# A decoder block with a selective scan: the context's transfer in two pieces, and sixteen all-ones products more ahead of the scans' first steps

## The chip, the cores and the metric

One Trainium2 chip, 8 cores, one program on each, one batch element a core. No core talks to another; all of them read from the same memory. The metric is the device time in microseconds (us) of the slowest core, as the median of several runs. The runs of the kernel before gave 207.16, 208.07 and 209.03 us, so a difference of about 1% is what can be told from no change here.

## The reference, cut to what matters

Two decoder layers on x (8, 256, 256) with a context (8, 256, 192). The first mixer is a selective scan in both directions over the 256 positions, with 512 inner channels and 16 states; then come cross attention to the context, a linear layer with ternary weights, a latent attention with 8 heads, a second cross attention and a low rank feed forward.

```
x = x + mamba(layernorm(x))                      # the part that matters here
    xz = in_proj(x); x, z = split(xz)
    for each direction:
        x = silu(causal_conv(x)); dtr, B, C = x_proj(x)
        delta = softplus(dt_proj(dtr)); A = -exp(A_log)
        h[l] = exp(delta[l] * A) * h[l-1] + delta[l] * B[l] * x[l]     # 16 states
        y[l] = sum over states of h[l] * C[l],  + x * D,  * silu(z)
x = x + cross_attention(layernorm(x), layernorm(context))
x = x + ternary_linear(layernorm(x)) ; + latent_attention ; + cross_attention(context, ...) ; + ffn
```

The normalised context (its mean and its reciprocal deviation, per position) is needed by both cross attentions, and the kernel works it out while it scans.

## The kernel before, in words

**Stages.** Loads, layernorm, in_proj, convolutions, projections (to about 25 us on the slowest core), 32 scan steps (to about 115 us), then the rest, a chain of products, norms and softmaxes (to the end). One scan step is one state of one direction, all 512 channels by 256 positions laid out as a tile of 128 x 1024. Steps 0 to 15 go forward, 16 to 31 backward.

**One step k on the engines.** There is no scheduler; each engine runs its own list in the order of the code and waits on semaphores.

- ScalarE makes the decay, four `exp` of 128x255 (L670), and in some steps also the injected term delta*B*x (L646, recorded at L601). It may run up to four steps ahead (`DBUF = 4`).
- GpSimd (POOL) makes the injected term of the other steps with two tensor_scalar of 128x512 (L452; the very first one in four of 128x256, L439) and reads out the state of the steps that VectorE doesn't: state times C, one tensor_tensor of 128x1024 whose two inputs lie in SBUF (L464). In its list there also stand, in step 3 and in step 5, a tensor_tensor of 128x512 that makes delta*x for the backward scans (L434), and behind the second one the context's variance and reciprocal root (L481, L483).
- TensorE turns the injected term into PSUM with eight transposes (`injected`, L1011, from `inject_step`), sums the read-outs with eight more (`summed`, L1030), lays out a row of C for VectorE's read-outs (`c_row`, L999), and does spare jobs named in `SPARE_JOBS` (L354) at given steps. "qb" in step 9 is the first that needs weights of the context's group; its wait on `context_in` is L941.
- VectorE runs the scan of 128x1024 (L1514, `scan_part`), and the read-outs of steps 2, 6, 10 and 14 (L1539). Its list puts the context's statistics between scans: after scan 3 and read-out 2 it waits for `context_in` (L1551) and does two batch-norm statistics (L1553); after scan 4 two aggregates (L1557) and a tensor_scalar of 128x2 that scales a weight column, called g_sc (L1558); after scan 7 and read-out 6 a scalar_tensor_tensor of 128x2, c_shift (L1561). ScalarE waits for c_shift ahead of the decay of step 9 (L658) and normalises the context then (L660).

The order of VectorE around the change is so: scan 3, read-out 2, wait for context, statistics (L1553), scan 4, aggregates (L1557), g_sc (L1558), scan 5, scan 6, scan 7. The order of GpSimd in the same stretch: injected term 6 (L452), read-out 3 (L464), read-out 4 (L464, waits for scan 4), delta*x second half (L434), L481, L483, injected term 8 (L452).

**Transfers.** SyncE issues all of them on one queue. Behind `xdbl_saved` it stores C to a scratch tensor, reads it back broadcast to all partitions in three pieces (L386), and then issues the context's group (2517 KB: 42 constant columns, the context itself, and nine weights, as one transfer, L388), the layers' group (4072 KB, L389), the rows (L390) and the mask (L391).

**Keeping TensorE's clock up.** `keep_warm(n, bank)` (L848) issues n products of an all-ones tile, 128x256 in bf16, into a bank that nobody reads. The code has 26 ahead of all work, 3 behind the first transposes, 12 ahead of the injection of step 2 (L1065) and more later. The first injection (step 0) is done in two halves, four transposes each (L1048 to L1051), as GpSimd gives the first term in two halves and VectorE scans step 0 in two halves.

Of the kernel before, what the change touches and what calls it, by code (L numbers as in the profile page):

```python
# [23 lines left out]
T = SEQ // P  # L24
# [32 lines left out]
DC = 192  # L57
# [13 lines left out]
for _name, _n in (("ln2_g", 2), ("ln2_b", 2), ("lnx_g", 2), ("lnx_b", 2), ("ln1_g", 2), ("ln1_b", 2), ("lnl_g", 2),  # L71
# [3 lines left out]
NLCOLS = sum(n for _, n in COLS.values())  # L75
# [8 lines left out]
IN_X, XP = 2 * DIN, CH * XD  # L84
CONTEXT = (("lcols", (P, NLCOLS)), ("ctx", (P, T, DC)), ("wk0", (P, 2, E0)), ("wv0", (P, 2, E0)), ("wq0", (P, 2, E0)),
           ("wq0t", (P, 2, DM)), ("wo0", (P, 2, DM)), ("wkv1", (P, 2, 2 * DM)), ("out_w", (P, CH, DM)))
LAYERS = (("wf", (P, 2, DM)), ("w_dq", (P, 2, LAT)), ("w_kv", (P, 2, LAT + ROPE)),
          ("uq_t", (DK, NH, LAT + 1)), ("uk_t", (DK, NH, LAT + 1)), ("uv_t", (DK, NH, LAT)), ("w_o", (DK, NH, DM)),
          ("fold_q", (P, NH, P)), ("wq1", (P, 2, DM)), ("wlkv1", (P, 2, 2 * DM)), ("wo1", (P, 2, DM)),
          ("u1", (P, 2, 2 * LR)), ("v1w", (P, FF // 2)), ("u2", (P, FF // P, LR)), ("v2w", (P, DM)))  # L90
GROUPS = {"head": HEAD, "inproj": INPROJ, "proj": PROJ, "context": CONTEXT, "layers": LAYERS}

# [8 lines left out]
def group_columns(group):  # L101
    return sum(columns(shape) for _, shape in GROUPS[group])
# [49 lines left out]
def chunks(ap):  # L152
# [1 line left out]
    return ap.rearrange("p (c l) -> p c l", c=CH)  # L154


SEMAPHORES = """x_in head_in in_x_in in_z_in proj_in_0 proj_in_1 context_in layers_in rows_in mask_in
    c_rows_0 c_rows_1 c_rows_2 c_stored out_stored b1_split b1_turned b1_saved
    consts pads diag_ready a_exped a_ready
    m_moments m_var m_rstd m_normed m_turned norm_t_saved  # L160
# [14 lines left out]
def decoder_kernel(nc, dram):  # L175
    with ExitStack() as stack:
        def sb(name, shape, dt=F32):
            return stack.enter_context(nc.sbuf_tensor(name, shape, dt))

        s = {n: stack.enter_context(nc.semaphore(n)) for n in SEMAPHORES}  # L180
        region = {g: sb(f"{g}_sb", [P, group_columns(g)]) for g in GROUPS}
# [123 lines left out]
        CB, SPARE = BK[6], BK[7]  # L305
# [38 lines left out]
        def half(ap, h):  # L344
            return ap[:, h * BANK:(h + 1) * BANK]
# [14 lines left out]
        def job(name):  # L360
            return JOBS.index(name)
# [3 lines left out]
        @block.sync  # L365
        def _(sp):
            sp.dma_start(x_sb[:, :, :], dram["x"].rearrange("p (t d) -> p t d", t=T)).then_inc(s["x_in"], 16)
            sp.dma_start(region["head"][:, :], dram["head"]).then_inc(s["head_in"], 16)
            sp.dma_start(region["inproj"][:, 0:IN_X], dram["inproj"][:, 0:IN_X]).then_inc(s["in_x_in"], 16)

            sp.wait_ge(s["in_x_in"], 16)
            sp.dma_start(region["inproj"][:, IN_X:2 * IN_X], dram["inproj"][:, IN_X:2 * IN_X]).then_inc(s["in_z_in"], 16)
            for d in range(2):
                for lo, n in ((d * XP, XP), (2 * XP + d * DIN, DIN)):
                    sp.dma_start(region["proj"][:, lo:lo + n], dram["proj"][:, lo:lo + n]).then_inc(s[f"proj_in_{d}"], 16)
            for d in range(2):

                sp.wait_ge(s["xdbl_saved"], d + 1)
                sp.dma_start(c_dram[d], xdbl[RANK + NSTATE:RANK + NSTATE + NPOOL, d, :]).then_inc(s["c_stored"], 16)
                sp.wait_ge(s["c_stored"], 16 * (d + 1))  # L380
                for g, (lo, hi) in enumerate(C_GROUPS):
                    src = c_dram[d:d + 1, lo:hi, :].partition_broadcast(P).rearrange("p a n l -> p (a n) l")
                    if d:

                        sp.wait_ge(s["read_pool"], hi)
                    sp.dma_start(c_rows[:, lo:hi, :], src).then_inc(c_in[g], 16)  # L386
                if d == 0:
                    sp.dma_start(region["context"][:, :], dram["context"]).then_inc(s["context_in"], 16)  # L388
                    sp.dma_start(region["layers"][:, :], dram["layers"]).then_inc(s["layers_in"], 16)  # L389
                    sp.dma_start(rows[:, :], dram["rows"].partition_broadcast(P).rearrange("p a n -> p (a n)")).then_inc(s["rows_in"], 16)  # L390
                    sp.dma_start(mask_u8[:, :], dram["mask"]).then_inc(s["mask_in"], 16)  # L391
            for t in range(T):
                sp.wait_ge(s["x_added"], 5 * T + t + 1)
                sp.dma_start(dram["out"].rearrange("p (t d) -> p t d", t=T)[:, t, :], x_sb[:, t, :]).then_inc(s["out_stored"], 16)
            sp.wait_ge(s["out_stored"], 16 * T)
# [432 lines left out]
        def _(pe):  # L828
# [19 lines left out]
            def keep_warm(n, bank):  # L848

                for _ in range(n):  # L850
                    pe.matmul(bank[:, 0:SEQ], spin[:, 0:P], spin, start=True, stop=True, skip_group_check=True)  # L851
# [48 lines left out]
            def b_turned(d):  # L900

                pe.wait_ge(s["xdbl_saved"], d + 1)
                if d:
                    pe.wait_ge(s["bt_saved"], d)
                for t in range(T):
                    at = (d * T + t) * 2 * NSTATE
                    last = pe.transpose(SPARE[:, at:at + 2 * NSTATE], xdbl[RANK:RANK + 2 * NSTATE, d, t * P:(t + 1) * P],
                                        ident[RANK:RANK + 2 * NSTATE, RANK:RANK + 2 * NSTATE])
                last.then_inc(s["bt_mm"], 1)
# [25 lines left out]
            def spare_begins(name):  # L935
                k = job(name)

                if k:
                    pe.wait_ge(s["spare_saved"], k)
                if name == "qb":  # L940
                    pe.wait_ge(s["context_in"], 16)  # L941
                elif name == "c_turn":
                    pe.wait_ge(s["c_normed"], T)
                elif name in ("du_0", "du_1"):
                    pe.wait_ge(s["du_ready"], 2 + ("du_0", "du_1").index(name) + 1)
                elif name == "ternary":
                    pe.wait_ge(s["abs_done"], 1)

            def spare_whole(name):
                spare_begins(name)  # L950
                if name == "c_turn":
                    last = turn_rows((SPARE, SPARE), c_norm, DC)
                elif name in ("du_0", "du_1"):
                    last = du_turn(1, ("du_0", "du_1").index(name), SPARE)
                elif name == "qb":

                    for e in range(2):
                        for c in range(2):
                            pe.matmul(SPARE[:, e * DH:(e + 1) * DH], wq0[:, c, e * P:(e + 1) * P], col("ln1_b", c).broadcast_to([P, DH]), start=c == 0, stop=c == 1)
                    for hh in range(2):  # L960
                        last = pe.matmul(SPARE[hh * QROW:(hh + 1) * QROW, 2 * DH:3 * DH], ident[:, 0:QROW], col("bkv").broadcast_to([P, DH]), start=True, stop=True)
                elif name == "ternary":
                    last = pe.matmul(CB[:, 0:1], ones[:, :], scales[:, 0:1], start=True, stop=True)
                last.then_inc(s["spare_mm"], 1)
# [37 lines left out]
            def du_turn(d, h, bank):  # L1002
                for t in range(T):
                    for i in range(2):
                        last = pe.transpose(bank[:, t * 2 * P + i * P:t * 2 * P + (i + 1) * P], chunks(du[d])[:, 2 * h + i, t * P:(t + 1) * P], ident[:, :])
                return last

            def injected(step, lo, hi):
                for c in range(lo, hi):
                    for t in range(T):  # L1010
                        last = pe.transpose(INJECT[step % 2][:, c * SEQ + t * P:c * SEQ + (t + 1) * P],  # L1011
                                            inject[:, step % INJ, t * DIN + c * P:t * DIN + (c + 1) * P], ident[:, :])
                last.then_inc(s["injected"], 1)
# [30 lines left out]
            for h in range(2):  # L1044
                pe.wait_ge(s["du_ready"], h + 1)
                du_turn(0, h, half(D[0], h)).then_inc(s["du_turned"], 1)
            b_turned(1)
            for h in range(2):  # L1048
                pe.wait_ge(s["inject_pool"], h + 1)
                pe.wait_ge(s["du_t_saved"], 2)  # L1050
                injected(0, 2 * h, 2 * h + 2)  # L1051

            def y_begins():
                for t in range(T):

                    pe.matmul(half(Y, t), spin[:, 0::2], spin.unsqueeze(1).broadcast_to([P, 2, SEQ]), start=True, stop=False, skip_group_check=True)
# [852 lines left out]
```

## Time and profile before

| | us |
|---|---|
| three runs, median (lowest, highest) | 208.07 (207.16, 209.03) |
| the profiled execution, its own time | 206.52 |
| span of its slowest core (core 2) | 204.7 |
| spans of the eight cores | 202.2 to 204.7 |
| TensorE busy on core 2 | 186.4 (91%) |
| VectorE busy on core 2 | 149.6 (73%) |
| ScalarE busy on core 2 | 132.2 (65%) |
| GpSimd busy on core 2 | 115.3 (56%) |

A span runs from a core's first instruction to its last, and 1.8 us of the execution's own time lie around the slowest one. "Busy" counts the time in which an engine has an instruction under way. The eight cores run the same program; where the same instruction comes later on one core than on another, something of the data's arrival, of a clock or of a contention was different there, and such differences can be read by putting the cores side by side. All times in rows are from each core's own start.

### The profile page before, as it was taken

The numbers are of one execution on the slowest core, as the hardware profiler recorded it, in microseconds if no ns is written. First come the engines' busy times: TensorE is split into PE (matmuls) and PEld (weight loads), VectorE is DVE, ScalarE is ACT, GpSimd is POOL, SyncE is SP. The second block draws the span as 40 slices with busy tenths as digits, with TensorE's granted clock in tenths as the row PEclk, the third lists the DMA queues.
The fourth block names the chain that finished last, engine by engine and source line by source line (L and its number), as shares of the span: only waits on it lengthen the run. The fifth ranks groups of instructions, "written<-read, shape, count | busy, mean of one in ns | idle before, by whom it ended". The sixth has DMA issues, their size and how long they took to land.

```text
span 204.7 us, 3513 instructions; the slowest of 8 cores (202.2 to 204.7 us)
## 1 busy us (share of the span) xinstructions
PE 186.4 (91%) x1289; PEld 144.8 (71%) x1289; DVE 149.6 (73%) x231; ACT 132.2 (65%) x323; POOL 115.3 (56%) x130
## 2 busy tenths in 40 slices
PE   7889869948999999999999999999879999989994
PEld 5646657946999788788988786676555578466573
DVE  3294569999689999999999648963796445585522
ACT  3556799990599999999988023354487234584171
POOL 1596099999299999999999841400233020062020
PEclk9999999995799999999999999999999999999999
DMA  5470999997120004000000000000000000000001
GB/s 146 113 208 12 216 274 342 332 337 230 52 102 3 0 0 157 2 0 3 0 0 3 0 0 0 0 5 0 0 0 3 2 0 0 3 0 0 3 0 51
DMA packets 2802, 13.30 MB, mean 65 GB/s; under 512 B 330, under 2 KB 994, under 8 KB 2530
## 3 DMA queue, kind: packets, MB, share of 16 engines
q1 hardware_dynamic: 2786, 13.09, 21.3%
q8 instruction: 10, 0.16, 0.3%
q14 instruction: 6, 0.05, 0.1%
HBM read 12.80 MB, written 0.29 MB: 64 GB/s over the span
## 4 chain that ended last, share of the span: by engine, by line
PE 59%; DVE 10%; ACT 5%; issue 1%; DVEq 0%; ACTq 0%
PE ps L1030 12%; PE ps L1011 12%; PE ps L1245 3%; PE ps L999 2%; PE ps L971 2%; PE ps L1320 2%; ACT delta_region L722 2%; PE ps L1367 2%; PE ps L1103 2%; DVE state L1514 2%; DVE stats_sb L1599 2%; PE ps L1258 1%; DVE x_sb L1615 1%; DVE negm L1690 1%; ACT b_region L722 1%
## 5 line engine op out<-in xcount | busy, mean ns | idle before, releaser
L464 POOL TENSOR_TENSOR ro_region<-state,b_region 128x1024 f32<-128x1024 f32 x20 | 47.3, 2375 | 0.3 <-PE ps L1030 0.3
L1011 PE MATMUL ps<-head_sb,inject 128*128 128x128 f32 x256 | 35.3, 282 | 6.7 <-DVE state L1514 4.6
L670 ACT ACTIVATE soft_region<-delta_region,a_neg 128x255 f32<-128x255 f32 x96 | 40.2, 507 | 0.0
L1011 PEld LDWEIGHTS ps<-head_sb,inject 128*128 128x128 f32 x256 | 29.8, 146 | 10.6 <-ACT inject L601 4.2
L1514 DVE TENSOR_TENSOR_SCAN state<-soft_region,ps 128x1024 f32<-128x1024 f32 x16 | 35.8, 2272 | 0.8 <-PE ps L1011 0.7
L1030 PE MATMUL ps<-head_sb,ro_region 128*128 128x128 f32 x256 | 34.2, 279 | 0.0
L1030 PEld LDWEIGHTS ps<-head_sb,ro_region 128*128 128x128 f32 x256 | 29.2, 144 | 3.0 <-issue 2.0
L506 POOL TENSOR_TENSOR x_sb<-x_sb,rows 128x512 f32<-128x512 f32 x4 | 5.2, 1295 | 33.4 <-DVE ro_region L1592 19.2
L452 POOL TENSOR_SCALAR inject<-inproj_sb,bt 128x512 f32<-128x512 f32 x34 | 23.2, 701 | 0.1
L1514 DVE TENSOR_TENSOR_SCAN state<-b_region,ps 128x1024 f32<-128x1024 f32 (+1 forms) x9 | 18.2, 2037 | 2.0 <-PE ps L1011 1.2
L601 ACT ACTIVATE inject<-inproj_sb,bt 128x512 f32<-128x512 f32 x28 | 18.7, 721 | 0.0
L1514 DVE TENSOR_TENSOR_SCAN soft_region<-soft_region,ps 128x1024 f32<-128x1024 f32 x8 | 18.2, 2270 | 0.6 <-ACT soft_region L670 0.3
L851 PE MATMUL ps<-ones 128*128 128x256 bf16 x92 | 14.0, 308 | 1.0 <-POOL eps_c L402 1.0
L670 ACT ACTIVATE b_region<-delta_region,a_neg 128x255 f32<-128x255 f32 x32 | 13.6, 507 | 0.0
L689 ACT ACTIVATE var_sb<-moments_sb,eps_c 128x1 f32<-128x1 f32 x10 | 2.9, 294 | 16.5 <-DVE moments_sb L1601 16.5
L851 PEld LDWEIGHTS ps<-ones 128*128 128x128 bf16 x92 | 9.9, 111 | 4.6 <-POOL eps_c L402 1.0
L464 POOL TENSOR_TENSOR ro_region<-soft_region,b_region 128x1024 f32<-128x1024 f32 x4 | 9.6, 2389 | 4.8 <-PE ps L1030 4.8
L542 POOL TENSOR_SCALAR delta_region<-delta_region,rinv_sb 128x512 f32<-128x512 f32 x4 | 2.7, 695 | 13.7 <-DVE rinv_sb L1718 13.7
L722 ACT ACTIVATE delta_region<-ps,negm 128x256 f32<-128x256 f32 x16 | 7.4, 481 | 3.5 <-DVE negm L1704 3.4
L1477 DVE SCALAR_TENSOR_TENSOR xc_region<-ps,head_sb,xc_region 128x256 f32<-128x256 f32 x18 | 7.2, 475 | 2.8 <-ACT xc_region L558 2.8
L1245 PE MATMUL ps<-head_sb,delta_region 128*128 128x128 f32 x48 | 7.4, 284 | 1.8 <-DVE delta_region L1738 0.9
L1245 PEld LDWEIGHTS ps<-head_sb,delta_region 128*128 128x128 f32 x48 | 5.1, 141 | 4.5 <-DVE delta_region L1738 1.8
(285 smaller groups left out, 355.7 us busy)
## 6 DMA issues: line engine op xcount, KB each, us to landing
layers_sb<-layers_dram SPq DMA_DIRECT2D x1, 4072.0 KB, 29.5
context_sb<-context_dram SPq DMA_DIRECT2D x1, 2517.0 KB, 17.0
b_region<-c_scratch SPq DMA_DIRECT2D x2, 768.0 KB, 6.8
inproj_sb<-inproj_dram SPq DMA_DIRECT2D x2, 512.0 KB, 5.4
b_region<-c_scratch SPq DMA_DIRECT2D x2, 512.0 KB, 4.6
proj_sb<-proj_dram SPq DMA_DIRECT2D x2, 256.0 KB, 6.1
b_region<-c_scratch SPq DMA_DIRECT2D x2, 256.0 KB, 4.6
rows<-rows_dram SPq DMA_DIRECT2D x1, 512.0 KB, 29.6
```

The lines of the kernel that those rows point to most:

```text
L452: last = pool.tensor_scalar(inject[:, step % INJ, :].rearrange("p (t e) -> p t e", t=T)[:, t, :], du_t[d][:, t, :], bt[:, d, t, n:n + 1], ...
L464: pool.tensor_tensor(chunks(readout[:, step % RO, :]), chunks(state[step % HBUF]), c_rows[:, n:n + 1, :].broadcast_to([P, CH, SEQ]), ALU.m ...
L506: pool.tensor_tensor(x_sb[:, :, :], x_sb[:, :, :], row(name).unsqueeze(1).broadcast_to([P, T, DM]), ALU.add).then_inc(s["x_biased"], 1)
L601: return act.activation(dst, src, ACT.Copy, scale=scale)
L670: last = act.activation(chunks(decay[step % DBUF])[:, c, lo:hi], chunks(delta[d])[:, c, lo:hi], ACT.Exp, scale=a_neg[:, d, at:at + 1])
L722: act.activation(pexp_of(quad)[:, r * keys:(r + 1) * keys], sp[:, r * keys:(r + 1) * keys], ACT.Exp, scale=scale, bias=negm_of(quad)[:, r: ...
L851: pe.matmul(bank[:, 0:SEQ], spin[:, 0:P], spin, start=True, stop=True, skip_group_check=True)
L1011: last = pe.transpose(INJECT[step % 2][:, c * SEQ + t * P:c * SEQ + (t + 1) * P], inject[:, step % INJ, t * DIN + c * P:t * DIN + (c + 1) ...
L1030: last = pe.matmul(half(Y, t)[:, c * P:(c + 1) * P], chunks(readout[:, step % RO, :])[:, c, t * P:(t + 1) * P], ident[:, :], start=False, ...
L1245: last = pe.transpose(turned_in(quad)[:, at:at + P], pexp_of(quad)[:, r * keys + kc * P:r * keys + (kc + 1) * P], ident[:, :])
L1477: dve.scalar_tensor_tensor(out=xc[d][:, c, :], in0=xpad[c][:, at:at + SEQ], scalar=tap, in1=xc[d][:, c, :], op0=ALU.mult, op1=ALU.add).the ...
L1514: dve.tensor_tensor_scan(state[step % HBUF][:, lo:hi][:, way], decay[step % DBUF][:, lo:hi][:, way], INJECT[step % 2][:, lo:hi][:, way], 0 ...
```

## The change

The context's group is loaded by two transfers: first the 42 columns and the context (426 columns of 4 bytes a partition, 218 KB), which raise `context_in`, then the weights (the other 2299 KB), which raise a new semaphore. The wait of the job "qb" takes both. VectorE's wait for the statistics stays on `context_in`. TensorE gets sixteen all-ones products more: 8 behind the second transpose of B, 3 behind the first half of injection 0, 5 behind the second half (`keep_warm(3 + 2 * h, CB)`).

```diff
+IN_C = NLCOLS + T * DC
...
-                    sp.dma_start(region["context"][:, :], dram["context"]).then_inc(s["context_in"], 16)
+                    sp.dma_start(region["context"][:, 0:IN_C], dram["context"][:, 0:IN_C]).then_inc(s["context_in"], 16)
+                    sp.dma_start(region["context"][:, IN_C:], dram["context"][:, IN_C:]).then_inc(s["context_w_in"], 16)
                     sp.dma_start(region["layers"][:, :], dram["layers"]).then_inc(s["layers_in"], 16)
...
                 if name == "qb":
                     pe.wait_ge(s["context_in"], 16)
+                    pe.wait_ge(s["context_w_in"], 16)
...
             b_turned(1)
+            keep_warm(8, CB)
             for h in range(2):
                 pe.wait_ge(s["inject_pool"], h + 1)
                 pe.wait_ge(s["du_t_saved"], 2)
                 injected(0, 2 * h, 2 * h + 2)
+                keep_warm(3 + 2 * h, CB)
```

## Rows read from the trace of the kernel before

**Rows 1.** Cores view: span and mean granted TensorE clock of each core.

```profile
core 0: 203.6 us, clock 1.000
...
core 2: 204.7 us, clock 0.983
...
core 4: 204.6 us, clock 1.000
...
core 7: 203.8 us, clock 0.992
```

**Rows 2.** Chain that ended last, core 0, 20 to 60 us: start, us, what.

```profile
22.01 18.69 DMA context_sb<-context_dram
```

**Rows 3.** Timeline of VectorE, core 4: start, us, instruction, [idle before, releaser].

```profile
41.77 0.62 DVE L1553 BATCH_NORM_STATS2 c_stats_sb<-context_sb 128x6 f32<-128x192 f32 x2 [2.45 <-DMA context_sb<-context_dram]
...
44.64 0.14 DVE L1558 TENSOR_SCALAR g_sc<-context_sb 128x2 f32<-128x2 f32 x1
44.68 4.46 DVE L1514 TENSOR_TENSOR_SCAN state<-soft_region,ps 128x1024 f32<-128x1024 f32 x2
```

**Rows 4.** Timeline of VectorE, core 5, at 31 us.

```profile
31.54 4.64 DVE L1514 TENSOR_TENSOR_SCAN state<-soft_region,ps 128x1024 f32<-128x1024 f32 x2 [1.02 <-PE ps L1011]
```

**Rows 5.** Windows of core 5 and then core 2; last columns: clock, DMA share, GB/s.

```profile
29.00:30.00 1.00, 0.73 (x4) 0.54 (x4) 0.91 (x2) 1.00 (x3) 1.00 (x2) 0.50 1.05 288
...
50.00:51.00 1.00, 1.00 (x5) 1.00 (x6) 1.00 (x1) 0.00 (x0) 0.70 (x2) 0.50 0.67 237
```

**Rows 6.** Timeline of VectorE, core 2, 38 to 49 us.

```profile
38.16 2.27 DVE L1514 TENSOR_TENSOR_SCAN state<-b_region,ps 128x1024 f32<-128x1024 f32 x1
...
40.48 4.06 DVE L1558 TENSOR_SCALAR g_sc<-context_sb 128x2 f32<-128x2 f32 x1
44.45 4.45 DVE L1514 TENSOR_TENSOR_SCAN state<-soft_region,ps 128x1024 f32<-128x1024 f32 x2
```

**Rows 7.** Timeline of GpSimd, core 2, 38 to 45 us.

```profile
38.55 2.42 POOL L464 TENSOR_TENSOR ro_region<-soft_region,b_region 128x1024 f32<-128x1024 f32 x1
40.88 2.42 POOL L464 TENSOR_TENSOR ro_region<-state,b_region 128x1024 f32<-128x1024 f32 x1
43.20 1.32 POOL L434 TENSOR_TENSOR delta_region<-delta_region,xc_region 128x512 f32<-128x512 f32 x1
44.61 0.19 POOL L481 TENSOR_SCALAR c_var_sb<-c_moments_sb 128x2 f32<-128x2 f32 x1
```

**Rows 8.** Timeline of VectorE, core 0: scan 5, then c_shift.

```profile
43.62 4.45 DVE L1514 TENSOR_TENSOR_SCAN state<-soft_region,ps 128x1024 f32<-128x1024 f32 x2
...
51.29 0.81 DVE L1561 SCALAR_TENSOR_TENSOR c_shift<-c_moments_sb,c_rstd_sb 128x2 f32<-128x2 f32 x1
```

**Rows 9.** Timeline of GpSimd, core 0, 49 to 54 us.

```profile
49.71 2.38 POOL L464 TENSOR_TENSOR ro_region<-state,b_region 128x1024 f32<-128x1024 f32 x1
52.06 1.36 POOL L452 TENSOR_SCALAR inject<-inproj_sb,bt 128x512 f32<-128x512 f32 x2
```

**Rows 10.** Timeline of VectorE, core 7: scans 5 and 6.

```profile
43.95 4.46 DVE L1514 TENSOR_TENSOR_SCAN state<-soft_region,ps 128x1024 f32<-128x1024 f32 x2
```

**Rows 11.** Timeline of GpSimd, core 4 and then core 7: read-out 3.

```profile
40.17 2.38 POOL L464 TENSOR_TENSOR ro_region<-soft_region,b_region 128x1024 f32<-128x1024 f32 x1
...
40.32 2.37 POOL L464 TENSOR_TENSOR ro_region<-soft_region,b_region 128x1024 f32<-128x1024 f32 x1
```

**Rows 12.** Timeline of TensorE, core 2, 24 to 31 us.

```profile
24.98 0.30 PE L907 MATMUL ps<-head_sb,xdbl 32*128 32x32 f32 x2
...
26.50 0.66 PE L1011 MATMUL ps<-head_sb,inject 128*128 128x128 f32 x4 [1.22 <-POOL inject L439]
...
27.41 0.66 PE L1011 MATMUL ps<-head_sb,inject 128*128 128x128 f32 x4 [0.26 <-POOL inject L439]
...
28.75 1.09 PE L1011 MATMUL ps<-head_sb,inject 128*128 128x128 f32 x8 [0.69 <-POOL inject L452]
...
29.68 1.47 PE L851 MATMUL ps<-ones 128*128 128x256 bf16 x12
```

More of the change, by code:

```diff
@@ L154, in chunks @@
     return ap.rearrange("p (c l) -> p c l", c=CH)
-SEMAPHORES = """x_in head_in in_x_in in_z_in proj_in_0 proj_in_1 context_in layers_in rows_in mask_in
+SEMAPHORES = """x_in head_in in_x_in in_z_in proj_in_0 proj_in_1 context_in context_w_in layers_in rows_in mask_in
     c_rows_0 c_rows_1 c_rows_2 c_stored out_stored b1_split b1_turned b1_saved
```

## The prediction

> **What bounds the kernel now.** I read the cores view first, then for each core the chain of waits, the timeline and the windows of clock between 20 and 60 us, as both edits act there. The spans differ by 2.5 us though the programs are the same [rows 1], so the question is where a core loses or wins those.
>
> The reader is to see three patterns. On cores 0, 1 and 4 VectorE waits for the context ahead of its statistics: 2.45 us on core 4 [rows 3], and on core 0 the transfer, 18.69 us from issue to landing, is itself in the chain [rows 2]. TensorE's clock stays up there. On cores 3, 5, 6 and 7 TensorE's granted clock falls to half, that is to 1.2 GHz, just ahead of or in the injections of steps 0 to 2 [rows 5], after a stretch in which TensorE mostly waited for GpSimd, and VectorE loses about 1 us (core 5, [rows 4]) and up to 1.7 us (cores 3 and 7) waiting for a transpose. These cores then hardly wait for the context, as they come to it late. Core 2 has neither: no early fall of the clock, no wait for the context. And core 2 is the slowest.
>
> What it has instead is g_sc, a tensor_scalar of two columns, that takes 4.06 us [rows 6] where it takes 0.14 on core 4 [rows 3]. It ends at 40.48 + 4.06 = 44.54. GpSimd runs three tensor_tensor without a gap from 38.55 to 43.20 + 1.32 = 44.52 [rows 7]. The second case of the kind: c_shift on core 0 ends at 51.29 + 0.81 = 52.10, and GpSimd's read-out ends at 49.71 + 2.38 = 52.09, where a tensor_scalar follows it [rows 8, 9]. The same coincidence within 0.02 us holds for c_shift on the other six cores 1 and 3 to 7, while on core 2, where GpSimd is idle at that point, c_shift takes 0.15. So I read both as one thing: a small VectorE instruction on SBUF can't start while GpSimd runs a tensor_tensor on SBUF, and it gets in when GpSimd's run of tensor_tensor ends. The scans and read-outs of VectorE, which take one input from PSUM, show nothing of it.
>
> Which cores are hit is a race. g_sc stands behind scan 4. GpSimd's read-out 4 needs scan 4 too. If GpSimd still runs read-out 3 when scan 4 ends, it goes on to read-out 4 and L434 without a pause, and g_sc is locked out for all of it: core 2, g_sc's start at 40.48 against read-out 3's end at 38.55 + 2.42 = 40.97, a lead of 0.5 us [rows 6, 7]. If scan 4 ends later than read-out 3, both are released together, g_sc slips in 0.02 us ahead and pays 0.14. That is what the wait for the context and the fall of the clock did for the seven other cores.
>
> From scan 5 on all cores are alike: span less start of scan 5 is 203.6 - 43.62 = 160.0 (core 0), 204.6 - 44.68 = 159.9 (core 4), 203.8 - 43.95 = 159.9 (core 7), and 204.7 - 44.45 = 160.25 on core 2 [rows 1, 3, 6, 8, 10]. The four others give 159.9 as well. So a core's span is the start of its scan 5 plus 159.9, and the sum can be made there.
>
> **The change part by part.**
>
> *The transfer in two.* The first piece is 218 KB of 2517. It stands behind the same transfers as before. The whole takes 16.6 to 19.6 us from issue, and 2299 of its 2517 KB now come behind the first piece, so that lands far ahead of scan 3's end; its ends are no wait and, if it gained nothing, today's. The wait goes from 2.45, 2.29 and 1.57 us to 0 on cores 4, 1 and 0, and from at most 0.2 elsewhere. SyncE issues one transfer more, 0.4 to 0.8 us by its issue rows, ahead of the layers' group, the rows, the mask and the second store of C. The layers are needed behind the scans, and the store's read-back waits until about 50 us in any case, so I put this at 0, with 0 to 0.5 us as ends. The weights' wait is in front of "qb" in step 9 (59 us on core 2), with the later injections and sums queued behind it on TensorE; the weights land at about 41, so 0, and there are over 15 us of cover.
>
> *The sixteen products.* Twelve of them take 1.47 us on core 2, so one costs at most 0.12 us. The 8 go behind L907, 24.98 + 0.30 = 25.28: to 26.24, and injection 0 starts at 26.50. The 3 follow four transposes, 26.50 + 0.66 + 0.36 = 27.52 against 27.41 for the second half: 0.1 us late at most, and less, as the 0.66 holds the last transpose's way to PSUM, which the next product doesn't wait for. VectorE is in the scan of the first half by then, which hides it. The 5: 27.52 + 0.66 + 0.60 = 28.78 against 28.75 for injection 1, the same bound [rows 12]. All lie in waits for GpSimd, so they cost 0 to 0.1; if the cover were gone, 16 x 0.12 = 1.9 us, and at half the clock twice that. What they bring: TensorE is busy through 25 to 29 us, and the early fall of the clock goes on cores 3, 5, 6 and 7 (1.0 to 1.7 us of VectorE's time). I think that likely but can't show it, as the same idle pattern on cores 0, 1, 2 and 4 brought no fall; its ends are 0 and 1.7.
>
> *What is late next.* With both delays gone every core arrives at g_sc as core 2 does: VectorE's list has no wait left that holds it, and GpSimd's list has no gap from injection 0 to the end of read-out 3 on any core (its read-out 3 starts 13.0 us after its first injected term on all cores). The lead of 0.5 us becomes theirs too: without its wait, core 4's scan 4 would end at 44.6 - 2.45 = 42.1, and read-out 3 ends at 40.17 + 2.38 = 42.55 [rows 3, 11]. Then g_sc waits until read-out 4 and L434 are done, 44.52 - 38.55 = 5.97 us after read-out 3's start [rows 7]. Core 4: 40.17 + 5.97 = 46.14, scan 5 at 46.07, against 44.68 now, which is 1.4 us later. Core 7: 40.32 + 5.97, scan 5 at 46.22, against 43.95, 2.3 us later. So the change takes away 1.0 to 2.5 us and gives back about 3.8.
>
> The stall has a tail: TensorE idles 3.5 us in it, and on core 2 its clock fell to half from 46.8 to 53.7 [rows 5]; all of that came to 160.25 - 159.9 = 0.35 us at the end. I take the 0.35 with it; its ends are 0 and 1.7, what the early fall cost.
>
> **The sum.** Core 7: 46.22 + 160.25 = 206.5; core 4 206.3; core 2 stays at 204.7. Slowest 206.5 against 204.7, +1.8 us, and with the 1.8 us around the span 208.3 against 206.52, its own time (+0.9%). The runs shown have a median 1.55 us above that execution. Late cores wait longer for the context, so part of those 1.55 may be a longer such wait, and that part the change would remove: at 3.8 us of wait on the latest core the change is even. So against the median the shift lies between 0 and 1.8; I take 1.3, nearer to the end that rows show, and forecast 208.07 + 1.3 = 209.4 us.
>
> The Trainium skill, SBUF — State Buffer, Who interferes with whom, says that VectorE and GpSimd share one pair of ports, that a tensor_scalar may need it, and that whoever issues first holds it for the whole instruction while the other blocks. By that rule this change can cost time. The trace agrees on the blocking (4.06 against 0.14 us) [rows 3, 6]. Taken by the letter, one instruction long, it would let g_sc in at the end of read-out 3, and the price would be 0.5 us and not 3.8; core 2's g_sc stayed out across two ends of instructions (40.97 and 43.3), so the trace decides for the long one.
>
> **The rivals.**
>
> 1. *GpSimd loses the race (not slower; in fact faster).* If the new products, or the first piece's traffic, shift the scans by over 0.5 us against GpSimd, scan 4 ends behind read-out 3 and g_sc pays 0.14. For it: 0.5 us is little, and it decides all. Against: the cover of the products holds on paper, and GpSimd's start hangs on the same VectorE copies. Scan 5 would then be 2.1 us after read-out 3's start (40.48 + 0.14 less 38.55): core 7 at 42.4, span 202.3, time 204.1 on the profile's scale, -2.4 us, 205.7 against the median.
> 2. *g_sc gets in at the next instruction's end.* Scan 5 at read-out 3's end, core 7 at 42.7, span 202.6, 204.4, or 206.0 against the median. Against it: g_sc on core 2 outlasted two such ends [rows 6, 7].
> 3. *The change does nothing that can be measured.* The slowest core of an ordinary run is already one with this stall or with a wait for the context of near 3.8 us. For it: core 2 is the slowest here, and the runs shown are slower than the profiled one. 208.1.
> 4. *Slower by more.* The idle 3.5 us of TensorE bring a fall of the clock that costs on late cores what the early one cost, 1.0 to 1.7 us instead of 0.35. It decides from where TensorE, and not VectorE, is what step 8 waits for. 208.3 + 1.0 = 209.3 on the profile's scale, 210.8 against the median.
>
> **How the numbers follow.** Forecast 0.55, rival 1 0.22, rival 2 0.04, rival 3 0.10, rival 4 0.09. Faster by over 1% (below 206.0) takes rival 1 and half of 2: 0.22 with rounding. Slower by over 1% (above 210.15) takes rival 4 and some 0.21 of the forecast's 0.55, as its shift of 0 to 1.8 us and the stall's tail reach there: 0.30. The rest, 0.48, is within 1%, which is about what a measurement of this kernel can tell from no change. Range 205.4 to 210.9: the low end takes in rival 1, the high end rival 4. The forecast's own range is 208.1 to 210.3.
>
> **What would show it right or wrong.** Right: the context's wait at L1553 is gone on all cores; the clock is 1.0 from 25 to 40 us; L1558 takes about 4 us on nearly all cores and ends where GpSimd's L434 ends; scan 5 starts 5.9 us after read-out 3's start; span less scan 5 is still 159.9 to 160.3. Wrong: L1558 at 0.14 us with scan 5 some 2.1 us behind read-out 3's start (rival 1), a transpose L1011 of steps 0 to 2 that now ends later than GpSimd's term plus 1 us (products not covered), or a wait in front of L959.

## The result, and the profile after

The changed kernel takes 209.62 us in the median against 207.84 for the kernel before on the same chips; the ratio is 1.0083 (95% interval 1.0057 to 1.0108), so it is 0.8% slower, or 1.7 us. Some executions are longer because cores show a lower granted clock, whatever the kernel; the ratios leave them out, and the profiled one here is such a one on core 4. So I read the other seven cores, and of these core 3, the slowest.

Cores view of the changed kernel:

```profile
core 0: 205.5 us, clock 0.982
...
core 3: 206.8 us, clock 0.983
core 4: 209.3 us, clock 0.967
core 5: 205.4 us, clock 0.983
```

The seven lie in 205.4 to 206.8, with a mean clock of 0.982 or 0.983 each; before, the eight lay in 202.2 to 204.7 with clocks from 0.983 to 1.000 [rows 1]. Timeline of VectorE, core 3 (line numbers are 3 to 6 higher than before):

```profile
39.77 0.61 DVE L1559 BATCH_NORM_STATS2 c_stats_sb<-context_sb 128x6 f32<-128x192 f32 x2
40.30 2.27 DVE L1520 TENSOR_TENSOR_SCAN state<-b_region,ps 128x1024 f32<-128x1024 f32 x1
42.48 0.22 DVE L1563 BATCH_NORM_AGGREGATE c_moments_sb<-c_stats_sb 128x2 f32<-128x6 f32 x2
42.62 4.04 DVE L1564 TENSOR_SCALAR g_sc<-context_sb 128x2 f32<-128x2 f32 x1
46.58 4.45 DVE L1520 TENSOR_TENSOR_SCAN state<-soft_region,ps 128x1024 f32<-128x1024 f32 x2
...
54.12 1.22 DVE L1545 TENSOR_TENSOR ro_region<-state,ps 128x1024 f32<-128x1024 f32 x1 [0.80 <-PE ps L1034]
55.26 0.15 DVE L1567 SCALAR_TENSOR_TENSOR c_shift<-c_moments_sb,c_rstd_sb 128x2 f32<-128x2 f32 x1
```

and of GpSimd on the same core:

```profile
40.71 2.37 POOL L467 TENSOR_TENSOR ro_region<-soft_region,b_region 128x1024 f32<-128x1024 f32 x1
43.04 2.36 POOL L467 TENSOR_TENSOR ro_region<-state,b_region 128x1024 f32<-128x1024 f32 x1
45.37 1.26 POOL L437 TENSOR_TENSOR delta_region<-delta_region,xc_region 128x512 f32<-128x512 f32 x1
46.72 0.19 POOL L484 TENSOR_SCALAR c_var_sb<-c_moments_sb 128x2 f32<-128x2 f32 x1
```

These are [rows 6] and [rows 7] once more. The statistics no longer wait for the context. g_sc starts at 42.62, 0.46 us ahead of the end of read-out 3 (40.71 + 2.37 = 43.08), and is held until 46.66, when GpSimd's third tensor_tensor has ended (46.63). On all eight cores it takes 4.03 to 4.07 us and ends 0.02 to 0.04 us behind L437. Scan 5 starts at 46.58, and 206.8 - 46.58 = 160.2 us are left, as on the core with the stall before; it is 160.2 to 160.3 on seven cores, 161.1 on core 4.

The products and the clock, timeline of TensorE and windows (columns as before) of core 3:

```profile
27.13 0.30 PE L910 MATMUL ps<-head_sb,xdbl 32*128 32x32 f32 x2
27.37 1.05 PE L854 MATMUL ps<-ones 128*128 128x256 bf16 x8
28.65 0.66 PE L1015 MATMUL ps<-head_sb,inject 128*128 128x128 f32 x4 [0.24 <-POOL inject L442]
29.14 0.49 PE L854 MATMUL ps<-ones 128*128 128x256 bf16 x3
29.56 0.66 PE L1015 MATMUL ps<-head_sb,inject 128*128 128x128 f32 x4
30.05 0.71 PE L854 MATMUL ps<-ones 128*128 128x256 bf16 x5
30.89 1.09 PE L1015 MATMUL ps<-head_sb,inject 128*128 128x128 f32 x8
```

```profile
30.00:35.00 5.00, 4.51 (x40) 3.84 (x39) 4.65 (x4) 5.00 (x12) 5.00 (x6) 1.00 1.01 248
...
45.00:50.00 5.00, 1.55 (x10) 1.39 (x10) 5.00 (x3) 3.11 (x7) 4.73 (x7) 0.79 0.98 319
50.00:55.00 5.00, 5.00 (x22) 4.02 (x21) 4.19 (x3) 0.00 (x0) 2.81 (x3) 0.52 0.74 278
```

The injections start 0, 0.91 and 2.24 us after the first one, against 0, 0.91 and 2.25 in [rows 12]: the products cost nothing where they stand. From 25 to 36 us the clock is 1.0 on every core. In the stall TensorE idles, and the clock falls behind it on all eight.

The transfers, core 3, KB and us from issue to landing:

```profile
context_sb<-context_dram SPq DMA_DIRECT2D x1, 2304.0 KB, 18.3
context_sb<-context_dram SPq DMA_DIRECT2D x1, 213.0 KB, 12.3
```

The pieces are 213 and 2304 KB in the units in which the whole is 2517 KB (the text ahead of the result has 218 and 2299, in mixed units; no sum hangs on it). The small piece needs 12.3 us, for a twelfth of the bytes, and 9.0 to 12.6 us over the eight cores; it stands in the same queue behind C's broadcast. Issued at 22.77, it lands at 35.1, 4.7 us ahead of the statistics.

Below, a core's times are often counted from VectorE's second copy of the projections (L1502 before, L1508 in the changed kernel), which takes out how late a core came there (21.4 to 26.5 us). On that scale scan 5 starts at 22.7 on all cores of the changed kernel, and at 19.9 to 21.4 on the seven cores of the kernel before that have no stall (22.8 on core 2).

### The profile page after: what moved, and what is told of

It is laid out like the page before. It is cut to its first block, busy times and chain, and to the rows that moved or that the text cites. A ratio compares the mean times of both kernels' runs of the same rounds, so it can differ in the third digit from the quotient of the medians.

```text
span 209.3 us, 3546 instructions; the slowest of 8 cores (205.4 to 209.3 us)
## 1 busy us (share of the span) xinstructions
PE 190.3 (91%) x1305; PEld 147.7 (71%) x1305; DVE 149.7 (72%) x231; ACT 132.2 (63%) x323; POOL 115.2 (55%) x130
## 4 chain that ended last, share of the span: by engine, by line
PE 58%; DVE 10%; ACT 5%; issue 1%; DVEq 0%; ACTq 0%
PE ps L1034 12%; PE ps L1015 11%; PE ps L1251 3%; PE ps L1003 2%; PE ps L975 2%; PE ps L1326 2%; ACT delta_region L725 2%; PE ps L1373 2%; PE ps L1109 2%; DVE state L1520 1%; DVE stats_sb L1605 1%; PE ps L1264 1%; DVE x_sb L1621 1%; DVE negm L1696 1%; DVE negm L1700 1%
## 5 line engine op out<-in xcount | busy, mean ns | idle before, releaser
L1034 PE MATMUL ps<-head_sb,ro_region 128*128 128x128 f32 x256 | 34.9, 283 | 0.0
L1034 PEld LDWEIGHTS ps<-head_sb,ro_region 128*128 128x128 f32 x256 | 30.0, 146 | 3.0 <-issue 2.0
L854 PE MATMUL ps<-ones 128*128 128x256 bf16 x108 | 15.8, 297 | 1.0 <-POOL eps_c L405 1.0
L854 PEld LDWEIGHTS ps<-ones 128*128 128x128 bf16 x108 | 11.2, 107 | 4.5 <-POOL eps_c L405 1.0
```

The lines of the kernel that those rows point to most:

```text
L1034: last = pe.matmul(half(Y, t)[:, c * P:(c + 1) * P], chunks(readout[:, step % RO, :])[:, c, t * P:(t + 1) * P], ident[:, :], start=False, ...
```

## The experiments

The theory (the lock): g_sc waits for GpSimd's run of tensor_tensor, and the two delays that the change takes away were what kept it out of that run. The rivals: the added products cost the time; or g_sc waits for something of its own, its data or its loading.

**One half of the change at a time.** The transfer in two without the products:

```diff
-            keep_warm(8, CB)
...
-                keep_warm(3 + 2 * h, CB)
```

> The changed kernel without its sixteen products; the transfer stays in two pieces. Lock theory: cores whose TensorE clock falls early (the cores 3, 5, 6, 7 of the profile before) reach g_sc after read-out 3 and pay 0.14 us; those without a fall pay 4 us. The slowest core is nearly always one that pays, so the time is that of the changed kernel within 0.3%, ratio to before 1.004 to 1.009. Rival (the products themselves cost the time): ratio 0.99 to 1.00, as the wait for the context of up to 2.5 us is gone and nothing is added.

Measured: 1.0014 (0.9982 to 1.0046). Neither range held it: it is below what I had for the lock and above the rival's, and its interval reaches into both, so here the profile decides and not the time. Windows, then VectorE, core 3 of this kernel:

```profile
30.00:35.00 5.00, 4.32 (x28) 3.86 (x28) 3.78 (x3) 5.00 (x13) 5.00 (x6) 0.66 1.02 269
```

```profile
43.78 0.13 DVE L1562 TENSOR_SCALAR g_sc<-context_sb 128x2 f32<-128x2 f32 x1
43.83 4.45 DVE L1518 TENSOR_TENSOR_SCAN state<-soft_region,ps 128x1024 f32<-128x1024 f32 x2
```

Five cores had the early fall and paid 0.13 or 0.14 us, three (0, 1 and 6) had none and paid 4.04 to 4.07; their spans are the three longest (205.9, 206.1, 205.1). The lock is there on just the cores that it should be on. In eight of its ten runs the slowest core has a mean clock of 0.975 to 0.984, and in the profile just the cores with the stall have such a one (0.981 to 0.983). So the slowest core very likely is one that pays, as expected. But only three to six of the eight cores have such a clock in a run, and whether the core that comes to the scans last is among them is chance. I put the smaller ratio to that; the times alone can't show it.

The products without the split:

```diff
+            keep_warm(8, CB)
...
+                keep_warm(3 + 2 * h, CB)
```

> The kernel before with the sixteen products and the transfer in one piece. Lock theory: no early fall of the clock; late cores wait 1.5 to 2.5 us for the context and then pay 0.14 us for g_sc, early ones don't wait and pay 4 us; ratio to before 0.998 to 1.004. Rival (the products cost the time): ratio as the whole change, about 1.008.

Measured: 1.0004 (0.9978 to 1.0029), as the lock has it. VectorE, core 2, the slowest:

```profile
41.99 0.62 DVE L1555 BATCH_NORM_STATS2 c_stats_sb<-context_sb 128x6 f32<-128x192 f32 x2 [2.66 <-DMA context_sb<-context_dram]
...
44.85 0.14 DVE L1560 TENSOR_SCALAR g_sc<-context_sb 128x2 f32<-128x2 f32 x1
```

Seven cores wait for the context and pay 0.13 or 0.14; the one that didn't wait (core 3) paid 4.03. The wait has a tail of its own on some cores: on cores 1 and 2, and on no other that waited, the clock fell behind it, and 160.5 us were left from scan 5 instead of 159.8 to 160.0. So each half alone moves nothing that can be measured, and only both together, which leave no core a delay, cost 0.8%. The products as the cause are out.

**g_sc out of VectorE's list.** ScalarE makes it ahead of its only use:

```diff
-                    dve.tensor_scalar(g_sc[:, :], lcols[...], sc_attn0, None, ALU.mult).then_inc(s["gq_scaled"], 1)
...
                 elif name == "gq":
+                    copy_scaled(g_sc[:, :], lcols[...], sc_attn0).then_inc(s["gq_scaled"], 1)
                     act.wait_ge(s["gq_scaled"], 1)
```

> The changed kernel with g_sc made by ScalarE just ahead of its only use (late in the scans), so that VectorE goes from scan 4 to scan 5. Lock theory: scan 5 starts 18.8 us after VectorE's second copy of the projections on every core instead of 22.7; GpSimd is then the later one, so about 3.5 of the 3.9 us come back: ratio to before 0.988 to 0.994, to the changed kernel 0.98. The clock doesn't fall around 47 us. Rival (the 4 us are a wait for something else, the context's columns or the instructions' own loading): the next VectorE instruction on that place takes the 4 us instead, ratio 1.008.

Measured: 0.9863 (0.9826 to 0.9901), a little below my range. VectorE, core 7:

```profile
42.09 0.23 DVE L1564 BATCH_NORM_AGGREGATE c_moments_sb<-c_stats_sb 128x2 f32<-128x6 f32 x2
42.23 4.43 DVE L1521 TENSOR_TENSOR_SCAN state<-soft_region,ps 128x1024 f32<-128x1024 f32 x2
...
49.87 1.28 DVE L1567 SCALAR_TENSOR_TENSOR c_shift<-c_moments_sb,c_rstd_sb 128x2 f32<-128x2 f32 x1
```

Scan 5 goes on at once, 18.8 us after the second copy on all cores, while GpSimd is in the same run of tensor_tensor: nothing else takes over the stall. The fall of the clock behind the stall is gone (mean clock 0.998 to 1.000 on seven cores; 0.992 on core 2, whose fall lies at 16 to 19 us, ahead of the scans). c_shift is held for 1.28 us now.

**g_sc at its place in another form**, with the factor 1/16 left out:

```diff
-                    dve.tensor_scalar(g_sc[:, :], lcols[...], sc_attn0, None, ALU.mult).then_inc(s["gq_scaled"], 1)
+                    dve.tensor_reduce(g_sc[:, :], lcols[...].unsqueeze(2), AX_X, ALU.add).then_inc(s["gq_scaled"], 1)
```

> The changed kernel with g_sc made at the same place by VectorE, from the same column, but as a tensor_reduce over an axis of one element; the factor 1/16 is left out. Lock theory, with the lock taken by the form of the instruction: 0.1 to 0.2 us, and scan 5 as in the run with g_sc on ScalarE. Rival (any VectorE instruction that reads SBUF there is held, or the column isn't there yet): 4 us as before.

VectorE, then GpSimd, core 7:

```profile
41.21 0.12 DVE L1564 TENSOR_REDUCE g_sc<-context_sb 128x2 f32<-128x2 f32 x1
41.25 4.46 DVE L1520 TENSOR_TENSOR_SCAN state<-soft_region,ps 128x1024 f32<-128x1024 f32 x2
```

```profile
39.32 2.36 POOL L467 TENSOR_TENSOR ro_region<-soft_region,b_region 128x1024 f32<-128x1024 f32 x1
41.64 2.36 POOL L467 TENSOR_TENSOR ro_region<-state,b_region 128x1024 f32<-128x1024 f32 x1
```

0.12 or 0.13 us on all cores, in the one execution of this kernel (204.98 us, so no ratio), from the same column, at the same place, in the middle of GpSimd's read-out 3. So the data is there and VectorE is free to read it; what is held is the form of the instruction. The Trainium skill, SBUF — State Buffer, Who interferes with whom, names these forms: a tensor_scalar may take the port pair that GpSimd also uses, a tensor_reduce doesn't on this chip. The two runs agree with that: 4.03 to 4.07 us for the one form and 0.12 or 0.13 us for the other.

**Useless work ahead of g_sc**, if it is a race. Three statistics whose results nobody reads:

```diff
                         dve.bn_stats(c_stats[:, t, :], ctx_sb[:, t, :]).then_inc(s["c_moments"], 1)
+                    for spent in (m_stats[:, 0, :], m_stats[:, 1, :], stats[:, 0, :]):
+                        dve.bn_stats(spent, ctx_sb[:, 0, :])
```

> The changed kernel with three batch-norm statistics more on VectorE ahead of scan 4, whose results nobody reads: 0.8 us of useless work, g_sc where it was. Lock theory: the useless work makes the kernel faster. Scan 4 ends 0.3 us behind read-out 3 instead of 0.5 us ahead, g_sc pays 0.14 instead of 4.0 us, scan 5 starts some 19.6 us after the second copy instead of 22.7; ratio to before 0.987 to 0.994, some 1.5% under the changed kernel. Rival (the 4 us are not a race with GpSimd's list): scan 5 comes 0.8 us later, ratio 1.010 to 1.013.

Measured: 0.9885 (0.9842 to 0.9928). VectorE, then GpSimd, core 3:

```profile
40.67 0.34 DVE L1561 BATCH_NORM_STATS2 stats_sb<-context_sb 128x6 f32<-128x192 f32 x1
40.93 2.27 DVE L1520 TENSOR_TENSOR_SCAN state<-b_region,ps 128x1024 f32<-128x1024 f32 x1
...
43.26 0.13 DVE L1566 TENSOR_SCALAR g_sc<-context_sb 128x2 f32<-128x2 f32 x1
```

```profile
40.55 2.39 POOL L467 TENSOR_TENSOR ro_region<-soft_region,b_region 128x1024 f32<-128x1024 f32 x1
43.28 2.37 POOL L467 TENSOR_TENSOR ro_region<-state,b_region 128x1024 f32<-128x1024 f32 x1 [0.33 <-DVE state L1520]
```

0.8 us more of work on VectorE and the kernel is 1.2% faster than before, some 2% faster than the changed one. GpSimd's read-out 3 ends at 42.94, waits 0.33 us for scan 4, and g_sc slips in 0.02 us ahead of read-out 4, on all eight cores. Scan 5 comes at 19.6 us. All three marks of the lock were forecast here (0.3 us behind, 0.14 us, 19.6 us). This is what the wait for the context and the low clock had done by accident.

**The stall's tail.** 24 products more in TensorE's idle stretch, so that the clock stays:

```diff
+                if step == 6:
+                    keep_warm(24, CB)
```

> The changed kernel, g_sc still on VectorE, with 24 all-ones products more in TensorE's idle stretch during the stall, ahead of injection 7. The stall of 4.0 us stays. If the low clock behind it costs what one core of the run with the products alone suggests (159.3 us from scan 5 to the end without a fall, 160.25 with it), the clock stays 1.0 and span less scan 5 is 159.2 to 159.5, ratio to before 1.002 to 1.006. Rival (the low clock's stretch is hidden): span less scan 5 stays 159.9 or more and the ratio 1.008.

Measured: 1.0139 (1.0101 to 1.0176), and span less scan 5 is 161.2 to 161.5 on seven cores (163.5 on core 1, whose clock fell from 59 to 70 us). The clock is 1.0 from 45 to 55 us on all cores as wanted, and the kernel is not faster but slower. My expectation fell, and the rival's too. It also rested on a misreading: the core that I had taken for one without a fall (core 3 of the run with the products alone, 159.3 us from scan 5 on) had a shorter one, from 49 to 53 us, half as long as the one behind a stall on the other kernels' cores. VectorE, then GpSimd, core 1:

```profile
52.01 1.19 DVE L1547 TENSOR_TENSOR ro_region<-state,ps 128x1024 f32<-128x1024 f32 x1
53.13 2.19 DVE L1569 SCALAR_TENSOR_TENSOR c_shift<-c_moments_sb,c_rstd_sb 128x2 f32<-128x2 f32 x1
```

```profile
52.93 2.37 POOL L467 TENSOR_TENSOR ro_region<-soft_region,b_region 128x1024 f32<-128x1024 f32 x1 [1.22 <-PE ps L1034]
```

It is the same lock on the other small instruction. Here TensorE's sums come early enough to let GpSimd start its next read-out 0.2 us ahead of c_shift, which is then held to its end (53.13 + 2.19 = 55.32, 52.93 + 2.37 = 55.30). In the changed kernel, with the clock down, GpSimd waits 3.96 us for a sum (core 3), and c_shift finds it idle: 0.15 us. So I took c_shift away from VectorE as well, on top of the 24 products, with g_sc left where it stalls:

```diff
+                    pool.wait_ge(s["c_rstd"], 1)
+                    pool.tensor_tensor(c_ms[:, 0:T], c_moments[:, :, 0], c_rstd[:, :], ALU.mult).then_inc(s["c_rstd"], 1)
+                    pool.wait_ge(s["c_rstd"], 2)
+                    pool.tensor_scalar(c_shift[:, :], c_ms[:, 0:T], -1.0, 1.0, ALU.mult, ALU.mult).then_inc(s["c_shifted"], 1)
...
-                if step == 7:
-                    dve.wait_ge(s["c_rstd"], 1)
-                    dve.scalar_tensor_tensor(out=c_shift[:, :], ...).then_inc(s["c_shifted"], 1)
```

> The kernel with 24 products in the stall (1.014, clock 1.0, c_shift 2.18 us) with c_shift made by GpSimd; g_sc is still on VectorE and stalls 4.0 us. If c_shift's lock is what made the filled stall slower than the unfilled one, scan 8 starts 30.5 to 31 us after the second copy instead of 32.5 and span less scan 5 is 159.0 to 160.3 instead of 161.3: ratio 1.000 to 1.006. Rival (the 24 products themselves come too late and hold up TensorE): 1.012 to 1.014, span less scan 5 161 or more.

Measured: 0.9901 (0.9869 to 0.9932), better than I had, scan 8 at 30.4 us and span less scan 5 at 157.2 to 157.5, 4.0 under the kernel above. 2.1 us are c_shift's lock. The rest I put to ScalarE, which here normalises the context right behind the stall instead of 8 us later (c_norm starts 24.5 us after the second copy on core 0, against 32.6 on core 1 of the kernel above), and so has its decays ready earlier; no run takes the two apart.

This run also shows that g_sc's stall alone isn't the whole price. All cores still stall for 4.0 us, and the kernel is 1% faster than the one before: a core takes 180.0 to 180.2 us from the second copy to its end, against 182.9 to 183.1 on seven cores of the changed kernel. ScalarE's list waits for c_shift ahead of the decay of step 9, 7.3 us on core 3 of the changed kernel and 0.2 us on core 0 here.

**What the pieces are worth without the lock.** g_sc on ScalarE alone, on the kernel before (neither split nor products):

> The kernel before with g_sc on ScalarE and nothing else. Lock theory: only the cores that come early pay the lock in the kernel before, the others pay 0.14 us and wait for the context or for the low clock; so the early cores gain 3.5 us, the slowest ones nearly nothing: ratio 0.993 to 1.000, spans of the cores with a wait for the context as before (start of scan 8 some 29 us after the second copy).

Measured: 1.0005 (0.9974 to 1.0037), nothing that can be told, at the upper end of my range: the late cores wait for the context in any case (up to 2.83 us). With the split and without the products:

> The transfer in two pieces and g_sc on ScalarE, without the sixteen products. The early fall of the clock is back on about half the cores and nothing makes up for it now: these start scan 8 some 1 us later than the others. Ratio to before 0.989 to 0.994, above the 0.986 with the products. Rival (the fall is hidden behind GpSimd): 0.986.

Measured: 0.9963 (0.9927 to 0.9998), a bit above my range. Five cores had the early fall and start scan 8 at 28.7 to 28.9 us instead of 27.6. So the products bring about 1% once the lock is gone (against 0.9863, and 0.9877 in a second measurement below; these are from other chips). Then both small instructions off VectorE, with split and products (the edits of g_sc and c_shift above together):

> The changed kernel with g_sc on ScalarE and c_shift made by GpSimd behind the context's reciprocal root (a tensor_tensor and a tensor_scalar of two columns), so that neither small instruction stands in VectorE's list. In the run with g_sc alone moved, c_shift waited 1.3 us for GpSimd and ScalarE got it at 27.7 us after VectorE's second copy of the projections. Lock theory: scan 8 starts some 1.3 us earlier, less the 0.5 to 0.7 us that GpSimd's two new instructions take in its full list: ratio to before 0.980 to 0.986. Rival (GpSimd is the bound there and VectorE's wait costs nothing): 0.986 to 0.990, the same as g_sc alone or worse.

Measured: 0.9873 (0.9839 to 0.9908), above my range and no better than g_sc alone had been on another chip (0.9863). The profiles differ all the same, so I ran both side by side:

> The changed kernel with g_sc on ScalarE once more, on one chip with the next one: ratio to before 0.984 to 0.990, span less the second copy 179.1 us on every core.

> The changed kernel with g_sc on ScalarE and c_shift on GpSimd once more. In the profiles a core takes 178.2 us from the second copy to its end against 179.1 with g_sc alone moved, so it should be 0.4 to 0.5% under the kernel beside it: 0.980 to 0.986. If what c_shift waits for were hidden anyway: the same as beside it.

Measured: 0.9877 (0.984 to 0.9914) and 0.9808 (0.9777 to 0.9838). Side by side c_shift's move is worth 0.7% by the ratios and 0.5% by the medians (204.89 and 203.95 us). The size is uncertain by as much: the same kernel gave 0.9873 and 0.9808 on two chips. What stands firm is the profile: from the second copy to its end a core takes 178.0 to 178.2 us in both profiles with c_shift moved, and 179.0 to 179.4 in both with g_sc alone moved. The last is the fastest kernel of the study, 203.95 us, 1.9% under the kernel before; its slowest core in the profile:

```profile
core 5: 201.9 us, clock 1.000
```

## Why the prediction came out as it did

- **The race.** Forecast: without its two delays every core comes to g_sc 0.5 us ahead of read-out 3's end. Measured 0.44 to 0.50 us, on all eight. The run with useless work is rival 1 (the race lost) brought about by a shift of 0.8 us. It also shows that the rival was priced too low: scan 5 came 2.71 to 2.75 us after read-out 3's start and not 2.1, as scan 4 has to end behind read-out 3, which alone takes 2.4.
- **The price.** Forecast: 5.97 us from read-out 3's start to the end of L434 (L437 in the changed kernel), scan 5 5.9 us after that start. Measured 5.92 on core 3 and 5.89 to 5.98 on all eight, and scan 5 5.84 to 5.92 us after the start. Rival 2 (held for one instruction only) is out: g_sc outlasted two ends of instructions on each core.
- **The rule behind the price.** The prediction had "a small VectorE instruction on SBUF" held by "a tensor_tensor". The first half was too wide and the second too narrow, and it is luck that no term of the sum hung on either. The aggregates just ahead of g_sc run from SBUF to SBUF inside read-out 3 in 0.22 us (42.48 on core 3), and the tensor_reduce at g_sc's place in 0.12: the form decides, not the size. And c_shift is held by a GpSimd tensor_scalar too, as the last section shows.
- **The products.** Forecast 0 to 0.1 us; measured 0. That they stop the early fall of the clock I had thought likely: by the granted clock between 25 and 37 us, of the 32 cores profiled without them 16 show the fall (4, 5, 2 and 5 of 8 in four kernels), of the 80 with them none.
- **The tail.** 0.35 us was forecast and came on seven of eight cores, as a number carried over from core 2. Its mechanism I had not seen: as far as the runs show, a long low clock costs time in the stretch but also makes GpSimd wait for TensorE's sums, and while it waits c_shift isn't locked out. With the clock held up, by 24 products, the lock is there and the stretch is 1 us longer; with a shorter fall and no lock (core 3 of the run with the products alone) it is 1 us shorter.
- **The transfer.** That the wait goes was right; "far ahead" was too much: 4.7 us on core 3, as the small piece takes 12.3 us behind what the queue already holds. SyncE's issue of the second piece took 1.70 us on core 3 and not 0.4 to 0.8; the 160.2 us from scan 5 on don't show it.
- **The step from the profile to the median.** The sum on the profile was +1.8 us, and I took 1.3, as part of the 1.55 us between the profiled execution and the median might be a longer wait for the context. Measured +1.7 us. The discount was the one term of the sum that was mis-sized, by 0.4 us; the sum on the rows alone would have been nearer. Rival 3 (nothing measurable) needed a discount of all 1.8. Why it didn't come stays open, as of the ordinary runs only spans and mean clocks are on record. Nor is the agreement as close as it looks, since how late the last core comes to the scans differs from run to run (the latest second copy is at 23.5 us in the profile before and at 23.9 on the seven cores after).

## What to carry to other kernels

Put the cores side by side before you take a wait away: the one core that already lacks it shows what is behind it. A wait on one engine can be what keeps two engines' lists out of step, and what is saved by removing it may be less than what they then do to each other; here two edits that each measured as nothing made 0.8% together. Keep a tensor_scalar or a scalar_tensor_tensor whose operands all lie in SBUF out of VectorE's list where GpSimd works on SBUF without a gap, however small it is: give it to ScalarE or GpSimd, or a form that isn't held.

## What the runs showed of the hardware that was not expected

- A tensor_scalar of 128x2 on VectorE was held for up to 4.09 us, over three GpSimd tensor_tensor in a row, and got in at none of the two borders between them. It got in within 0.04 us of the end of the last one. The Trainium skill, SBUF — State Buffer, SBUF: two separate sides, says that whoever starts first has the pair for the whole instruction; here the run of instructions counted.
- c_shift, held in the same way, got in where a GpSimd tensor_scalar followed without a gap (52.09 and 52.06 in [rows 8, 9]). A GpSimd tensor_scalar holds it as well, for one instruction. Core 2 of the run with the products alone, VectorE, then GpSimd:

```profile
53.72 0.28 DVE L1563 SCALAR_TENSOR_TENSOR c_shift<-c_moments_sb,c_rstd_sb 128x2 f32<-128x2 f32 x1
```

```profile
53.31 1.36 POOL L452 TENSOR_SCALAR inject<-inproj_sb,bt 128x512 f32<-128x512 f32 x2
```

It got in at 54.00, the border between the two (53.31 + 0.68 = 53.99); three other cores, in this run and in the one with g_sc alone moved on the kernel before, show the same (0.30 to 0.34 us). So c_shift gets in at borders at which the next GpSimd instruction is a tensor_scalar, and g_sc didn't at borders at which it is a tensor_tensor. Whether the instruction that waits or the one that follows makes the difference was not tried.

- The kernel whose TensorE clock fell to half for some 7 us was faster than the one in which 24 more products held it up to 57 us or later: 160.2 to 160.3 us from scan 5 to the end against 161.2 to 161.5, on seven cores each (ratios 1.0083 and 1.0139, whose intervals just overlap). c_shift's lock, 2.2 us, is there in the second only.
